# Attention of a decoder layer: the turned block sums leave the ring of maximum tiles

### What does this kernel compute?

```
scores = jnp.einsum('bqhd,bkhd->bhqk', q, k) * scale
probs = jax.nn.softmax(scores, axis=-1)
attn = jnp.einsum('bhqk,bkhd->bqhd', probs, v).reshape(B, T, D_MODEL)
```

### What was edited?

The turned sums no longer take a slot of the maxima's ring. `turn_sums` writes them into the next bank of the scores' ring, behind the unit's four scores; ScalarE copies that bank to a new SBUF tensor, `turned_sums`, behind the unit's four exponentials (`read_turned`), and counts it on `exp`. VectorE takes the reciprocals from there one unit later (`inverse`), and GpSimd multiplies (`attention_gpsimd`). The last block of each attention goes as before (`turn_last_sums`, `last_result`). The numbers of the scores shift by one for each block turned before (`score_at`). `turn_row` and what follows an attention on TensorE wait for GpSimd's products (`result`).

```diff
@@ -714,13 +715,24 @@
...
-                            self.result_slot[b - 1], at = at, at + 1
+                            self.result_unit[b - 1] = self.n * b + kt
                         if step == RANK_AT:
                             self.rank_slot, at = at, at + 1
                 if rows:
                     self.token_slot, at = at, at + 1
-                self.result_slot[BLOCKS - 1] = at
+                self.result_slot = at
                 self.slots = at + 1
+
+            def score_at(self, unit):
+
+                return 4 * unit + sum(1 for u in self.result_unit.values() if u < unit)
+
+            def turned_at(self, b):
+                return self.score_at(self.result_unit[b]) + 4
+
+            def results(self, tiles):
+
+                return min(4 * -(-tiles // GRP), BLOCKS - 1)
 
             def prob(self, k):
                 return prob_ring[:, k % 8, :]
@@ -796,6 +808,7 @@
                 slot = at.turn_slot[i]
+                pe.wait_ge(z["result"], at.results(i + 1))
@@ -809,9 +822,17 @@
                 last.then_inc(z["m_ready"], 1)
 
             def turn_sums(b):
-                slot = at.result_slot[b]
+                k = at.turned_at(b)
+                pe.wait_ge(z["exp"], k - 2)
+                pe.wait_ge(z["o_sb"], b + 1)
+                for q in range(GRP):
+                    last = pe.transpose(score_bank[k % 3][:, q * P:(q + 1) * P], o_sb[:, q * P:(q + 1) * P], ident[:, :])
+                last.then_inc(z["score"], 1)
+
+            def turn_last_sums():
+                slot = at.result_slot
                 pe.wait_ge(z["m_free"], slot - 1)
-                pe.wait_ge(z["o_sb"], b + 1)
+                pe.wait_ge(z["o_sb"], BLOCKS)
                 for q in range(GRP):
                     last = pe.transpose(m_tile[slot % 2][:, q * P:(q + 1) * P], o_sb[:, q * P:(q + 1) * P], ident[:, :])
                 last.then_inc(z["m_ready"], 1)
@@ -858,20 +879,29 @@
             def read_sums(b):
                 act.wait_ge(z["pv"], at.n * (b + 1))
                 if b:
-                    act.wait_ge(z["m_ready"], at.result_slot[b - 1] + 1)
+                    act.wait_ge(z["score"], at.turned_at(b - 1) + 1)
                 act.activation(o_sb[:, :], o_bank, ACT.Copy).then_inc(z["o_sb"], 1)
+
+            def read_turned(b):
+                k = at.turned_at(b)
+                act.wait_ge(z["score"], k + 1)
+                if b:
+                    act.wait_ge(z["result"], b)
+                act.activation(turned_sums[:, :], score_bank[k % 3], ACT.Copy).then_inc(z["exp"], 1)
 
             for b in range(BLOCKS):
                 for kt, m in at.tiles:
                     unit = at.n * b + kt
                     for i in range(4):
-                        k = 4 * unit + i
+                        k = at.score_at(unit) + i
                         act.wait_ge(z["score"], k + 1)
                         if i == 0 and unit >= 2:
                             act.wait_ge(z["pv"], unit - 1)
-                        act.activation(at.prob(k)[0:m, :], score_bank[k % 3][0:m, :], ACT.Exp, scale=SCALE).then_inc(z["exp"], 1)
+                        act.activation(at.prob(4 * unit + i)[0:m, :], score_bank[k % 3][0:m, :], ACT.Exp, scale=SCALE).then_inc(z["exp"], 1)
                     if kt == 0 and b:
                         read_sums(b - 1)
+                    if at.result_after(b, kt):
+                        read_turned(b - 1)
             read_sums(BLOCKS - 1)
 
         def attention_vector(dve, at):
@@ -892,15 +922,21 @@
                     dve.transpose(nm_T[:, b % 2, :, :].rearrange("p q r -> p (q r)"),
                                   nm[:, b % 2, :, :].rearrange("p q r -> p (q r)")).then_inc(z["nm_T"], 1)
 
-            def result(b):
-                slot = at.result_slot[b]
+            def inverse(b):
+                dve.wait_ge(z["exp"], at.turned_at(b) + 1)
+                if b:
+                    dve.wait_ge(z["result"], b)
+                dve.reciprocal(rden[:, :].rearrange("p (q a) -> p q a", a=4),
+                               turned_sums[:, :].rearrange("p (q a d) -> p q a d", q=GRP, a=4)[:, :, :, D]).then_inc(z["recip"], 1)
+
+            def last_result():
+                b, slot = BLOCKS - 1, at.result_slot
                 turned = m_tile[slot % 2][:, 0:512].rearrange("p (q a d) -> p q a d", q=GRP, a=4)
                 by_q = rden[:, :].rearrange("p (q a) -> p q a", a=4)
                 dve.wait_ge(z["m_ready"], slot + 1)
-                if b:
-                    dve.wait_ge(z["m_free"], at.result_slot[b - 1] + 1)
+                dve.wait_ge(z["result"], b)
                 dve.reciprocal(by_q, turned[:, :, :, D]).then_inc(z["recip"], 1)
-                dve.wait_ge(z["recip"], b + 1)
+                dve.wait_ge(z["recip"], BLOCKS)
                 dve.tensor_tensor(attn_tok[:, b // 4 * GRP:(b // 4 + 1) * GRP, b % 4 * 4 * D:(b % 4 + 1) * 4 * D]
                                   .rearrange("p q (a d) -> p q a d", a=4),
                                   turned[:, :, :, 0:D], by_q.unsqueeze(3).broadcast_to([P, GRP, 4, D]), ALU.mult).then_inc(z["m_free"], 1)
@@ -928,15 +964,26 @@
                         route_constants(dve)
                         dve.wait_ge(post["post_norm"], 3 * ROWS_IN_TAIL)
                         choose(dve, range(ROWS_IN_TAIL), moe["moe_early"])
-                    if at.result_after(b, kt):
-                        result(b - 1)
+                    if at.result_after(b, kt - 1):
+                        inverse(b - 1)
                     if step == RANK_AT:
                         dve.wait_ge(z["m_ready"], at.rank_slot + 1)
                         early_places(dve, m_tile[at.rank_slot % 2], z["m_free"], at.rank_slot + 1)
             if at.rows:
                 dve.wait_ge(z["m_ready"], at.token_slot + 1)
                 early_indices(dve, m_tile[at.token_slot % 2], z["m_free"], at.token_slot + 1)
-            result(BLOCKS - 1)
+            last_result()
+
+        def attention_gpsimd(pool, at):
+
+            z = at.s
+            turned = turned_sums[:, :].rearrange("p (q a d) -> p q a d", q=GRP, a=4)
+            by_q = rden[:, :].rearrange("p (q a) -> p q a", a=4)
+            for b in range(BLOCKS - 1):
+                pool.wait_ge(z["recip"], b + 1)
+                pool.tensor_tensor(attn_tok[:, b // 4 * GRP:(b // 4 + 1) * GRP, b % 4 * 4 * D:(b % 4 + 1) * 4 * D]
+                                   .rearrange("p q (a d) -> p q a d", a=4), turned[:, :, :, 0:D],
+                                   by_q.unsqueeze(3).broadcast_to([P, GRP, 4, D]), ALU.mult).then_inc(z["result"], 1)
@@ -1643,6 +1690,7 @@
             band_gpsimd(pool)
             late_gpsimd(pool, cross_late, cross_q)
             residual_bias(pool)
+            attention_gpsimd(pool, cross)
```

More of the change, by code:

```diff
@@ L684, in decoder_layer_kernel @@
         o_sb = sb("o_sb", [P, QG])
+        turned_sums = sb("turned_sums", [P, QG])
         rden = sb("rden", [P, GRP * 4])
@@ L702, in __init__ @@
                 self.s = {n: ctx.enter_context(nc.semaphore(f"{name}_{n}")) for n in (
-                    "m_ready", "m_free", "nm", "nm_T", "q_max", "score", "exp", "pv", "o_sb", "recip")}
-                self.item_slot, self.result_slot, at = {n: n for n in range(ITEMS + LEAD)}, {}, ITEMS + LEAD
+                    "m_ready", "m_free", "nm", "nm_T", "q_max", "score", "exp", "pv", "o_sb", "recip", "result")}
+                self.item_slot, self.result_unit, at = {n: n for n in range(ITEMS + LEAD)}, {}, ITEMS + LEAD
                 self.turn_slot, self.row_slot = {}, {}
@@ L773, in score @@
             def score(b, kt, i):
-                m, k, a = at.tiles[kt][1], 4 * (at.n * b + kt) + i, at.heads_at(b, kt)[i]
+                m, k, a = at.tiles[kt][1], at.score_at(at.n * b + kt) + i, at.heads_at(b, kt)[i]
                 if kt == 0 and i == 0:
@@ L786, in sums @@
                 m, low, width = at.tiles[kt][1], step * QG // steps, QG // steps
-                pe.wait_ge(z["exp"], 4 * (unit + 1))
+                pe.wait_ge(z["exp"], at.score_at(unit) + 4)
                 if kt == 0 and b:
@@ L852, in attention_tensor @@
                 early_tokens_tensor(pe, m_tile[at.token_slot % 2], z["m_ready"])
-            turn_sums(BLOCKS - 1)
+            turn_last_sums()
         def attention_scalar(act, at):
@@ L1654, in _ @@
             moe_constants(pool)
+            attention_gpsimd(pool, selfa)
             moe_gpsimd(pool)
@@ L1672, in _ @@
             pe.wait_ge(cross.s["m_free"], cross.slots)
+            pe.wait_ge(cross.s["result"], BLOCKS - 1)
             pe.wait_ge(s["k_const"], 8)
@@ L1679, in _ @@
             pe.wait_ge(selfa.s["m_free"], selfa.slots)
+            pe.wait_ge(selfa.s["result"], BLOCKS - 1)
             post_tensor(pe)
```

### Where does the old version spend its time?

How to read it: one execution, slowest core, us unless ns; L and a number is a source line. 1 busy time by engine, 2 the same in 40 slices (tenths; PEclk the granted TensorE clock), 3 DMA queues, 4 the chain that set the end, 5 groups by cost and what they waited for, 6 DMA issues and landing times.

```text
span 1692.9 us, 35395 instructions
## 1 busy us (share of the span) xinstructions
PE 1588.1 (94%) x14142; PEld 661.7 (39%) x14142; DVE 1384.1 (82%) x2012; ACT 1251.5 (74%) x2426; POOL 173.1 (10%) x206
## 2 busy tenths in 40 slices
PE   7977899999999999997899999999999999998997
PEld 6855422222222222225542222222222222337996
DVE  5755889999999999905589999999999999785654
ACT  1135488888888888884537999999999999874563
POOL 2102510000000000000146000000000000002443
PEclk9989989999999999989988999999999999998999
DMA  6000000000000000000000300000000001122111
GB/s 168 0 22 18 1 1 2 1 2 2 2 1 2 1 1 2 2 1 1 1 1 1 113 2 2 1 2 2 2 1 2 2 1 52 51 62 63 57 54 34
DMA packets 34135, 31.20 MB, mean 18 GB/s; under 512 B 10812, under 2 KB 30846, under 8 KB 33982
## 3 DMA queue, kind: packets, MB, share of 16 engines
q1 hardware_dynamic: 31246, 21.99, 4.6%
q0 software_dynamic: 2736, 7.08, 1.4%
HBM read 22.63 MB, written 6.68 MB: 17 GB/s over the span
## 4 chain that ended last, share of the span: by engine, by line
PE 72%; DVE 19%; ACT 5%; issue 2%; SPq 1%; DMA 0%; POOLq 0%; DVEq 0%
PE bank L791 22%; PE bank L780 16%; DVE nm_part L883 15%; PE s_pair L768 11%; PE s_pair L1265 4%; PE bank L1289 4%; ACT p_arena L872 2%; PE s_pair L188 2%; PE bank L587 2%; PE bank L607 1%; PE s_pair L816 1%; ACT o_sb L862 1%; PE bank L178 1%; PE s_pair L370 1%; PE bank L370 1%
## 5 line engine op out<-in xcount | busy, mean ns | idle before, releaser
L883 DVE TENSOR_REDUCE nm_part<-s_pair 128x1 f32<-128x802 f32 (+1 forms) x1024 | 1072.1, 1101 | 72.7 <-PE s_pair L768 68.0
L872 ACT ACTIVATE p_arena<-bank 128x512 f32<-128x512 f32 (+1 forms) x1856 | 1006.0, 596 | 145.5 <-PE bank L780 122.3
L791 PE MATMUL bank<-p_arena,v_aug 128*32 128x256 f32 (+1 forms) x7424 | 599.6, 395 | 14.9 <-ACT o_sb L862 12.2
L768 PE MATMUL s_pair<-x_and_k,q_arena 48*128 48x401 f16 (+1 forms) x2048 | 591.4, 363 | 13.8 <-DVE nm_part L883 13.2
L780 PE MATMUL bank<-q_arena,x_and_k 49*128 49x512 f16 (+1 forms) x1856 | 570.1, 387 | 4.4 <-issue 2.5
L791 PEld LDWEIGHTS bank<-p_arena,v_aug 128*32 128x32 f32 (+1 forms) x7424 | 147.9, 108 | 358.3 <-ACT p_arena L872 263.6
L780 PEld LDWEIGHTS bank<-q_arena,x_and_k 49*128 49x128 f16 (+1 forms) x1856 | 122.6, 94 | 323.4 <-ACT p_arena L872 289.6
L768 PEld LDWEIGHTS s_pair<-x_and_k,q_arena 48*128 48x128 f16 x2048 | 126.3, 94 | 181.6 <-DVE nm_part L883 117.7
L1192 POOL DMA_INDIRECT x_and_k<-x_rows,attn_tok x19 | 23.1, 1214 | 657.0 <-DVE attn_tok L1436 607.1
L1265 PE MATMUL s_pair<-q_arena 128*128 128x128 f32 x608 | 72.9, 279 | 4.1 <-issue 2.1
L1265 PEld LDWEIGHTS s_pair<-q_arena 128*128 128x128 f32 x608 | 72.2, 196 | 5.4 <-issue 2.4
(11 more groups left out here) (266 smaller groups left out, 1183.1 us busy)
## 6 DMA issues: line engine op xcount, KB each, us to landing
q_arena<-nm_T SPq DMA_DIRECT2D x512, 0.2 KB
x_and_k<-in_L_ffn_W SPq DMA_DIRECT2D x4, 1024.0 KB, 5.5
v_aug<-in_L_ffn_W SPq DMA_DIRECT2D x8, 512.0 KB, 6.0
res_rows<-x_and_k SPq DMA_DIRECT2D x1, 2048.0 KB, 8.7
x_rows<-src_sb SPq DMA_DIRECT2D x4, 512.0 KB, 2.9
x_and_k<-in_x SPq DMA_DIRECT2D x1, 1536.0 KB, 10.8
p_arena<-in_ctx SPq DMA_DIRECT2D x12, 128.0 KB, 2.0
q_arena<-in_L_attn_W_qkv SPq DMA_DIRECT2D x1, 768.0 KB, 5.6
```

Of the source, the lines that this page charges most:

```text
L768: last = pe.matmul(m_tile[slot % 2][:, part * 512:part * 512 + at.width], q_op[rows, pair, at_q:at_q + P], k_op[rows, pair, k0:k0 + at.wid ...
L791: last = pe.matmul(o_bank[32 * a:32 * a + 32, low:low + width], v_aug[0:m, kt, b % 4 * 4 + a, :], at.prob(4 * unit + i)[0:m, low:low + wid ...
L872: act.activation(at.prob(k)[0:m, :], score_bank[k % 3][0:m, :], ACT.Exp, scale=SCALE).then_inc(z["exp"], 1)
L883: dve.tensor_reduce(nm_part[:, b % 2, qt, a, c:c + 1], m_tile[slot % 2][:, :].rearrange("p (h k) -> p h k", h=2)[:, :, 0:at.width], AX.XY, ...
```

### What were the times without the change?

| | |
|---|---|
| median of 3 runs | 1691.4 us (1690.34 to 1697.38) |
| the profiled execution: its time, its span | 1694.64 us, 1692.9 us |
| busy: PE, VectorE, ScalarE, GpSimd | 1588.1, 1384.1, 1251.5, 173.1 us |
| mean granted clock of TensorE | 0.974 of full speed |

### What was predicted before the run?

TensorE was taken to bound cross blocks, TensorE and VectorE both full in self blocks. Gains of 8.4 (cross) and 2.2 (self) make 10.6 us, off the 1691.4 median: 1680.8, said as 1681; range 1675 to 1690.

### Faster or slower?

New time over old: 0.9911, so faster.

The changed kernel takes 1680.69 us (median of 5 runs, 1678.81 to 1681.61); the kernel before, beside it, 1697.38 (5 runs, 1690.34 to 1703.04). The ratio is 0.9911, 95% interval 0.9882 to 0.9939: faster by 0.9%. The forecast was 1681. Where some executions of a kernel ran at a clearly lower granted clock, its median in this text counts them and its ratio does not. The profiled span fell from 1692.9 to 1679.6 us, by 13.3.

The account below looks back on a forecast made before the run.

Parts of the forecast that it names:

- Cross block, 0.60 forecast: Cross block's turning on TensorE: two waits for the maxima's ring go, 0.60 us a block, 14 blocks, 8.4 us.
- The term 0.26: Cross turning, first wait: transposes lose 0.26 us to `m_free` after the item's last matmul, and would start at once.
- The other, 0.34: Cross turning, second wait: the next item waits 0.34 us for the slot ahead of the turned sums; this goes.
- I cost them at nothing here: Cross block, VectorE: 0.2 us of separate reciprocals vanish in idleness; without that cover they cost 14 x 0.2 = 2.8 us.
- A cover of 0.38: Cross block, VectorE: 0.38 us of idleness behind the third reduction, taken to hide the reciprocals.
- Self block, 0.16 forecast: Self turning: item and reduction come 0.36 us earlier, less 0.20 for reciprocals; 0.16 a block, 2.2 us over 14.
- The reciprocals' 0.20: Self block, VectorE: assumed price of the separate reciprocals from SBUF, 0.20 us, with 0.16 and 0.29 kept as alternatives.
- margins 0.08 and 0.14: ScalarE's exponential behind the copy ends before the fourth score needs it, by 0.08 us (cross) and 0.14 us (self).
- rival 1: ScalarE's copy at each turning not hidden, TensorE waits, at most 0.48 us each; 1694, or 1685 with a third; chance 0.23.
- Rival 2: VectorE in the cross block takes back half of the 8.4 us, as reductions and items hold each other; 1685; chance 0.09.
- Rival 3: GpSimd's product stalls VectorE's reductions for its 0.73 us, 20.4 us lost, 9.8 net; 1701, slower; chance 0.03.
- Rival 4: Self block gains VectorE's whole 0.58 us, giving blocks of 37.1; 16.5 us in all, 1675; chance 0.08.

Follow-up runs that it names:

- relief alone: Kernel before, with ScalarE copying the turned sums, later reciprocals on VectorE and GpSimd multiplying, but the sums keeping their maxima-ring slot: 1691.98 us, ratio to before 0.9995.
- the ring alone: Changed kernel, but VectorE multiplies again from the SBUF copy, right behind the reciprocals, and GpSimd has no product: 1696.79 us, ratio to before 1.0016.

### Why was the prediction right, and where its terms were not?

The sum was 8.4 + 2.2 = 10.6 us; the blocks gave 6.8 + 3.3 = 10.1. The total hides two errors of opposite sign.

- **Cross block, 0.60 forecast, 0.485 measured.** The mechanism held: both waits are gone, and the kernel with the second wait put back shows that the slot of the next item carries it. The term 0.26 was mis-sized: I took the free distance from matmul to transposes as the 0.18 of two like matmuls; it is 0.28, so 0.44 - 0.28 = 0.16 was to be had. The other, 0.34 (the rows named give 0.84 - 0.49 = 0.35), measured 0.84 - 0.54 = 0.30. Together 0.46, which leaves 0.02 open. Their separate use was also wrong: the first counts only once the second is gone.
- **"I cost them at nothing here"** nearly held for the reciprocals (0.06), but not for its reason. A cover of 0.38 would have hidden most of a product as well, and the product, at that place, took back the whole 0.485. In the cross block VectorE's relief was needed as much as the slot, and neither gives anything alone: the kernel with relief alone and the one with the ring alone are both at before's length.
- **Self block, 0.16 forecast, 0.235 measured.** The item came 0.36 earlier, as said: its second matmul starts 0.82 behind the transposes (1098.82, 1099.64), where it was 1.18. The reciprocals' 0.20 was too much: a second set costs 0.115. With it the term would have been 0.36 - 0.115 = 0.245. The 0.25 duration of the earlier trace rows is no price; from SBUF the 30 take 0.245 each, by this group of the changed kernel (busy us, mean ns, idle before):

```profile
L929 DVE RECIPROCAL rden<-turned_sums 128x16 f32<-128x16 f32 x30 | 7.3, 245 | 21.8 <-ACT turned_sums L890 21.8
```

  The Trainium skill ("VectorE: DVE Perf Modes", TRN2 errata) has a fixed extra latency for SBUF sources, and 58 cycles from SBUF against 120 from PSUM ahead of the elements. The durations show no difference either way: 0.245 from SBUF, 0.25 from PSUM.
- **ScalarE's copy hidden, margins 0.08 and 0.14** (rival 1): right. The copy sits in the gap, and a second costs all but 0.07 to 0.10 of its 0.49.
- **Rival 2** (only one place pays) didn't come, but its mechanism, reductions and items holding each other, is what the kernel with VectorE's product shows. **Rival 3** (GpSimd blocks VectorE) is refuted, by three products as by one. The product takes 0.62, not 0.73. **Rival 4**'s 37.1 wasn't reached: VectorE still waits 0.37 at the turning, until that is moved.
- **The end.** 1680.7 against 1681 is closer than the terms deserve. The sum was set on a median of 1691.4; the run beside it gave 1697.4, and some 4 us of the profiled 13.3 are a stretch of half clock.

### What carries over to other kernels?

When two engines share a ring of two slots, a visitor in it costs a wait behind it, not only its own time; find which of its waits comes last and price that one, since the earlier one is free as long as the later stands. An engine's idle time summed over a block says nothing of cover at one place: ask how many slots lie between it and the engine that bounds. And put an insertion on the engine that feeds where it is furthest ahead and the other one has work of its own: here the two together were worth 0.47 a self block, as much as the change itself gave the cross block.

### What did the hardware show that I had not expected?

- Executions differ in how long TensorE stays at 1.2 GHz. Eleven of the kernel before in one job had mean granted clocks of 0.960 to 0.981 and took 1716.2 to 1685.9 us. Kernels that are nearly the same differ alike: 78 us at 1.2 GHz in all in the changed kernel's profile, 138 in that of the kernel with the reciprocals twice (one stretch of 61 us at 845), 162 in that with the reciprocals at once. Their single times were 1710.68 and 1717.97, though their blocks differ from the change's by 0.12 at most. A block's length at full clock measures such an edit; a single total does not.
- From a half-item's last matmul to a full transpose, without a wait, TensorE takes 0.28 us, where two such matmuls start 0.18 apart. What in the switch costs the 0.10 wasn't tried.
- Durations overstate prices: ScalarE's copies of 0.60 follow each other at 0.49, VectorE's reductions of 1.21 at 1.13, and its reciprocals of 0.24 at 0.16.
